# One table window less on ScalarE: tanh moved beside a silu, and the slots of a software pipeline set anew

### Which function is being tuned?

```python
def ssm(hidden):                       # one sequence
    h = layernorm(hidden) * norm_w + norm_b
    x, z = split(h @ in_proj_w.T)
    x = silu(causal_conv(x, conv_w) + conv_b)
    dt, B, C = split(x @ x_proj_w.T)
    dt = softplus(dt @ dt_proj_w.T + dt_proj_b)
    for t in tokens:                   # the scan
        state = exp(dt[t] * A) * state + dt[t] * x[t] * B[t]
        y[t] = (state * C[t]).sum(-1)
    return (y + x * D) * silu(z) @ out_proj_w.T + hidden

def ffn(x):                            # x = layernorm(hidden + ssm(hidden))
    m = k0 * x[t-1] + k1 * x[t] + k2 * x[t+1]
    paths = (m @ W1 + b1) @ W2 + b2    # 9 paths
    scores = tanh(m @ Wo1 + bo1) @ Wo2 + bo2
    return layernorm(x + paths[argmax(scores)])
# the end: layernorm(x + ffn(x))
```

### What does the change do?

The windows were the slots of silu of x (q = 1, 13, 29, 45) and of the first three groups' tanh (q = 43, 59, 75), seven in all. Now a tanh whose slot lies at most 4 slots ahead of a silu's is taken in that one's window: the first group's, 43 to 45. The other groups' stay, and six windows are left. The tables of slots, the banks of the last group and `MIXW` (the slot in which GpSimd prepares the path masks' columns and the scaled first weights) are set anew as well. Slots of one table move by 1 or 2, some of the last group by up to 10.

```diff
--- before.py
+++ after.py
@@ -56,18 +56,18 @@
 
 
 
-BEFORE = dict(TRANSPOSE=-24, PROJ_XA=-21, PROJ_XB=-21, SILU=-19, PROJ_DBL=-19, PROJ_DT=-18, SOFT=-15, POOL_SOFT=-13,
+BEFORE = dict(TRANSPOSE=-25, PROJ_XA=-22, PROJ_XB=-21, SILU=-19, PROJ_DBL=-19, PROJ_DT=-18, SOFT=-14, POOL_SOFT=-12,
               PROJ_Z=-13, PROJ_B=-7, XD=-19, PARTS=-17, Z_ACT=-12, TR_ACT=-24)
-PAST = dict(X1B=7, GATE0=-5, GATE1=2, OUT0=2, OUT=2, STAT1=5, ROOT1=5, NORM1=6, X1T=4, MIX=6, HB=11, HA=13,
-            HA_ACT=14, SCORES=13, CHOOSE=14, CHOICE=15, CHOICE8=16, KEEP=17, DVE_KEEP=18, SECOND0=20, SECOND=20,
-            STAT2=24, ROOT2=25, NORM2=26, ROOT3=37, NORM3=39, OUT3=38, X1T_ACT=6, MIX_ACT=9)
-
-NEAR = dict(X1B=10, GATE0=-6, GATE1=2, OUT0=2, OUT=3, STAT1=3, ROOT1=3, NORM1=7, X1T=4, MIX=10, HB=11, HA=12,
-            HA_ACT=13, SCORES=13, CHOOSE=13, CHOICE=14, CHOICE8=14, KEEP=17, DVE_KEEP=17, SECOND0=19, SECOND=19,
-            STAT2=23, ROOT2=25, NORM2=26, ROOT3=32, NORM3=27, OUT3=33, X1T_ACT=8, MIX_ACT=10)
-LAST = dict(X1B=9, GATE0=-7, GATE1=1, OUT0=2, OUT=2, STAT1=3, ROOT1=1, NORM1=6, X1T=14, TABLE=14, HB=15, HA=19,
-            HA_ACT=29, SCORES=17, CHOOSE=17, CHOICE=22, CHOICE8=29, KEEP=23, DVE_KEEP=19, SECOND0=15, SECOND=39,
-            STAT2=20, ROOT2=30, NORM2=26, ROOT3=36, NORM3=27, OUT3=26, X1T_ACT=6)
+PAST = dict(X1B=9, GATE0=-5, GATE1=2, OUT0=2, OUT=2, STAT1=5, ROOT1=5, NORM1=6, X1T=4, MIX=7, HB=11, HA=13,
+            HA_ACT=14, SCORES=12, CHOOSE=14, CHOICE=15, CHOICE8=15, KEEP=17, DVE_KEEP=17, SECOND0=20, SECOND=20,
+            STAT2=24, ROOT2=25, NORM2=26, ROOT3=37, NORM3=39, OUT3=38, X1T_ACT=6, MIX_ACT=10)
+
+NEAR = dict(X1B=8, GATE0=-6, GATE1=2, OUT0=3, OUT=3, STAT1=3, ROOT1=4, NORM1=7, X1T=4, MIX=10, HB=11, HA=12,
+            HA_ACT=12, SCORES=13, CHOOSE=13, CHOICE=14, CHOICE8=14, KEEP=17, DVE_KEEP=17, SECOND0=19, SECOND=19,
+            STAT2=24, ROOT2=28, NORM2=25, ROOT3=33, NORM3=33, OUT3=34, X1T_ACT=8, MIX_ACT=11)
+LAST = dict(X1B=9, GATE0=-7, GATE1=1, OUT0=2, OUT=2, STAT1=3, ROOT1=-2, NORM1=4, X1T=10, TABLE=15, HB=15, HA=19,
+            HA_ACT=25, SCORES=17, CHOOSE=17, CHOICE=22, CHOICE8=30, KEEP=27, DVE_KEEP=18, SECOND0=15, SECOND=49,
+            STAT2=25, ROOT2=31, NORM2=27, ROOT3=35, NORM3=30, OUT3=28, X1T_ACT=7)
 
 FIRST_B = 4
 
@@ -75,11 +75,11 @@
 LATE = 4
 STEPS = UNITS + 1 + max(*LAST.values(), max(NEAR.values()) - 2 * W) // 2
 
-LASTBANK = dict(out=6, HB=5, HA0=5, scores=2, choice=2, MA0=4, MB=2, Y=3)
+LASTBANK = dict(out=3, HB=4, HA0=5, scores=2, choice=2, MA0=4, MB=2, Y=3)
 BANK = dict(transpose=1, x=0, dbl=1, dt=1, z=0, out=1, x1t=1, mix=1, HB=1, HA0=0, HA1=1, scores=1, choice=0, MA0=1,
             MA1=1, MB=0, Y=0)
 
-MIXW = 46
+MIXW = 49
 PROLOGUE = [("transpose", 0, 0), ("xa", 0, 0), ("xb", 0, 1), ("dbl", 0, 0), ("transpose", 1, 1), ("x", 1, 0),
             ("z", 0, 1)]
 
@@ -959,7 +959,14 @@
                          ).then_inc(free_sem("choice", c), 1)
 
             last_group = FFNS[-1]
-            windows = sorted({before(c, "SILU") for c in range(1, NC)} | {past(c, "HB") for c in FFNS[:-1]})
+            loads = {before(c, "SILU") for c in range(1, NC)}
+
+            def hidden_window(c):
+
+                near = [w for w in loads if 0 <= w - past(c, "HB") <= 4]
+                return min(near) if near else past(c, "HB")
+
+            windows = sorted(loads | {hidden_window(c) for c in FFNS[:-1]})
 
             def z_window(c):
 
@@ -971,7 +978,7 @@
                     return
                 table("silu_and_others")
                 for c in FFNS[:-1]:
-                    if q == past(c, "HB"):
+                    if q == hidden_window(c):
                         copy_last_hidden(c)
                 for c in range(1, NC):
                     if q == before(c, "SILU"):
```

### What does the profiler show before the change?

One profiled execution on the slowest core, in us unless ns is written; L12 is line 12 of the kernel. 1 busy time (PEld: TensorE's weight loads), 2 busy tenths in 40 slices (PEclk: granted clock), 3 DMA queues, 4 the chain that ended last, 5 costly groups with the idle time before them and its releaser, 6 DMA issues.

```text
span 191.8 us, 2646 instructions; the slowest of 8 cores (186.5 to 191.8 us)
## 1 busy us (share of the span) xinstructions
PE 148.6 (77%) x766; PEld 92.2 (48%) x766; DVE 149.6 (78%) x254; ACT 129.9 (68%) x315; POOL 129.5 (68%) x106
## 2 busy tenths in 40 slices
PE   6866979798455799747898744999978998869740
PEld 2335956475341366343446422765342576529620
DVE  4387798976799999399996779997997499982533
ACT  4345878896967584986679794146988067954942
POOL 0347235995889999979999997959987638410000
PEclk9999995658856557865578675588865585855875
DMA  4605381499857970265980011572000000000100
GB/s 72 194 0 137 90 209 52 114 172 214 194 139 184 185 189 0 75 91 124 215 195 1 3 47 37 94 127 44 0 0 0 3 0 27 2 3 2 41 27 14
DMA packets 10000, 15.91 MB, mean 83 GB/s; under 512 B 2561, under 2 KB 7297, under 8 KB 9986
## 3 DMA queue, kind: packets, MB, share of 16 engines
q1 hardware_dynamic: 9986, 15.75, 36.9%
HBM read 13.15 MB, written 2.59 MB: 82 GB/s over the span
## 4 chain that ended last, share of the span: by engine, by line
PE 29%; ACT 20%; DVE 18%; issue 11%; POOL 11%; DMA 6%; SPq 3%; DVEq 0%; POOLq 0%; ACTq 0%
DVE st L1257 7%; ACT dec L902 6%; PE bank L509 5%; POOL yc L1087 4%; DMA bc_rep<-bc_rows 4%; PE by_bank L603 4%; POOL st L1066 4%; PE bank L621 3%; DMA head<-in_head 2%; ACT L972 2%; DVE sp_t L1180 2%; ACT L985 2%; PE bank L549 2%; PE bank L617 2%; SPq L443 2%
## 5 line engine op out<-in xcount | busy, mean ns | idle before, releaser
L1257 DVE TENSOR_TENSOR_SCAN st<-dec,st 128x996 f32<-128x996 f32 (+2 forms) x40 | 73.9, 1858 | 10.1 <-ACT dec L902 10.0
L1087 POOL TENSOR_TENSOR yc<-st,bc_rep 128x992 f32<-128x992 f32 (+2 forms) x39 | 70.5, 1814 | 15.6 <-DVE st L1257 15.5
L902 ACT ACTIVATE dec<-dt_rep,head 128x248 f32<-128x248 f32 (+2 forms) x156 | 58.7, 421 | 11.1 <-DVE st L1257 11.1
L1066 POOL TENSOR_TENSOR st<-du_rep,bc_rep 128x992 f32<-128x992 f32 (+2 forms) x18 | 35.5, 1974 | 0.6 <-DMA bc_rep<-bc_rows 0.6
L603 PE MATMUL by_bank<-yc,mid 128*32 128x248 f32 (+2 forms) x320 | 30.0, 466 | 1.5 <-POOL yc L1087 1.5
L1240 DVE TENSOR_TENSOR st<-du_rep,by_bank 128x992 f32<-128x992 f32 (+2 forms) x18 | 18.1, 1004 | 2.8 <-DMA du_rep<-du_rows 2.8
L509 PE MATMUL bank<-ht,wcx 128*128 128x248 f32 (+1 forms) x64 | 18.3, 458 | 0.0
L509 PEld LDWEIGHTS bank<-ht,wcx 128*128 128x128 f32 x64 | 14.9, 258 | 3.7 <-issue 1.5
L603 PEld LDWEIGHTS by_bank<-yc,mid 128*32 128x32 f32 x320 | 8.7, 130 | 14.4 <-issue 7.6
L911 ACT ACTIVATE rs<-mv,eps 128x2 f32<-128x2 f32 (+2 forms) x14 | 4.1, 291 | 15.9 <-DVE mv L1278 10.4
L621 PE MATMUL bank<-tail,zs 128*128 128x128 f32 (+1 forms) x36 | 9.4, 403 | 3.5 <-DVE zs L1265 3.5
(11 more groups left out here) (182 smaller groups left out, 267.8 us busy)
## 6 DMA issues: line engine op xcount, KB each, us to landing
dt_rep<-dt_rows SPq DMA_DIRECT2D x24, 124.0 KB, 4.3
du_rep<-du_rows SPq DMA_DIRECT2D x24, 124.0 KB, 4.8
bc_rep<-bc_rows SPq DMA_DIRECT2D x12, 186.0 KB, 4.5
tail<-in_tail SPq DMA_DIRECT2D x1, 800.0 KB, 5.1
dt_rows<-dtv SPq DMA_DIRECT2D x6, 124.0 KB, 1.8
du_rows<-duv SPq DMA_DIRECT2D x6, 124.0 KB, 1.8
bc_rep<-bc_rows SPq DMA_DIRECT2D x4, 156.0 KB, 3.4
dt_rep<-dt_rows SPq DMA_DIRECT2D x8, 62.0 KB, 3.3
```

The costliest lines, as they stand in the source:

```text
L902: last = activate(cols[:, j, 1:], times[:, j, :], ACT.Exp, scale=a_cols[:, J * k + j, n:n + 1])
L1066: tt(segments(s)[:, :, 1:], replicas(du_rep, c)[:, :, k, :], bc_of(c)[:, 0, n, :].unsqueeze(1).broadcast_to([P, J, CH[c]]), ALU.mult).then ...
L1087: tt(products_of(s), segments(s)[:, :, 1:], bc_of(c)[:, 1, n, :].unsqueeze(1).broadcast_to([P, J, CH[c]]), ALU.mult).then_inc(cmul_done, 1)
L1257: nc.vector.tensor_tensor_scan(states, dec[s % 2][:, 0:size], states, 0.0, ALU.mult, ALU.add).then_inc(scan_done, 1)
```

### What were the times without the change?

| | before |
|---|---|
| time, median of 3 runs (lowest to highest) | 192.62 us (192.14 to 192.87) |
| profiled execution: time, span of the slowest core | 193.9 us, 191.8 us |
| spans of the 8 cores | 186.5 to 191.8 us |
| PE, DVE busy | 148.6, 149.6 us |
| ACT, POOL busy | 129.9, 129.5 us |
| table loads in the windows (L972, L985) | 7 + 7, 9.0 + 9.0 us |

### What was predicted before the run?

Around 95 to 112 us VectorE's scan was taken to set the pace, with ScalarE's decays falling behind. Terms of -2.0 + 0.3 to 1.0 + 0.7 - 0.6, about -1.4 us, gave 191.1 us, range 189.0 to 193.0 us.

### What happened to the run time?

Run time went up by 1.3%.

The kernel after takes 195.04 us (median of 4 runs, 194.82 to 195.30) against 192.38 us (192.02 to 192.87). The ratio is 1.0131, with a 95% interval of 1.0096 to 1.0166: slower by 1.3%. The forecast was 191.1 us, faster. (Medians here are over all runs; ratios leave disturbed runs out and are taken against the kernel before on the same chip, so where the two differ the ratio counts.)

A forecast was written before the change was run, and what follows sets the result against it.

The forecast's parts named there:

- About 2 us of the 2.56 saved on ScalarE should reach the end.: Around 95 to 112 us, merging windows removes two ScalarE table loads (2.56 us); about 2 us shortens the kernel.
- the stretch of 6.0 busy microseconds in 6.0: GpSimd is busy 6.0 of 6.0 us from 100 to 106 us, so part of the 2.56 us gain goes.
- The softplus moves behind a product with B; the first rows go out 0.7 us later.: Second chunk's VectorE softplus starts near 33.4 instead of 31.46 us; rows it feeds perhaps 0.7 us later.
- a size that "shrinks" by itself: In the second chunk's softplus on VectorE, one 1.45 us pass was expected to shrink despite the later start.
- VectorE may wait about 1 us for the late mask columns.: Mask columns and scaled weights come at q = 49, beside the masks reading them; VectorE may wait about 1 us.
- A transpose ahead of a sum gives back 0.6 us.: Among the early effects of the retuned constants, a transpose ahead of a sum returns about 0.6 us.
- The other side: Early 0.7 us delay and 2 us mask wait add up, saved loads queue on full GpSimd: 193.3 us; slower, chance 0.12.

### Why was the prediction wrong?

**The main cause: the two slots of softplus, GpSimd's above all, moved by one.** The kernel after took 195.04 us against 192.38 (ratio 1.0131), where 191.1 us was forecast. The change moved GpSimd's softplus sum from 13 to 12 slots ahead of its chunk, and VectorE's softplus from 15 to 14. At the new slot GpSimd runs one more product with B (2.3 us) before it stops to wait for softplus. VectorE's softplus pass, which reads two operands from SBUF, gets through late while GpSimd has work: in chunk 3 it took 6.01 us instead of 0.65 us on core 6, ending 0.53 us after GpSimd's last product, and it and its second pass together 6.84 instead of 3.15 us. The scan stands behind them. (That is one core; in the mean of all eight, the step with this pass grew from 5.8 to 7.5 us.) Moving the two slots alone in the kernel before cost 2.3% (196.46 us, ratio 1.0232), GpSimd's alone 2.5% (1.0247), VectorE's alone nothing (0.9994). Putting both back in the kernel after took its ratio from 1.0131 to 0.9956. Either one alone put back there won little: 1.0107 for VectorE's, 1.0102 for GpSimd's. So the cost comes from the order of both engines' work, and only the pair accounts for the loss.

**"About 2 us of the 2.56 saved on ScalarE should reach the end."** The size was about right for this kernel: with its slots, taking the windows apart again cost 2.15 us by the medians (197.19 against 195.04) and 2.9 us by the ratios (1.0282 against 1.0131). The step from scan 23 to scan 24 (of 40, counted from 0) shrank from 6.5 to 3.6 us. But it was right by circumstance. With the merge alone in the kernel before, nothing was left (ratio 1.0047, interval 0.9998 to 1.0096): 3.0 us won there, 2.6 us lost in the next step, where the softplus pass took 6.5 us, held up by GpSimd's products, which 3.2 us of weights had pushed back. With those weights moved behind the softplus, the merge and that move together gave 1.7% (188.65 us). So a full GpSimd did take the gain, as the stretch of 6.0 busy microseconds in 6.0 hinted, but through one pass of VectorE, and only as long as work without a deadline stood ahead of that pass.

**"The softplus moves behind a product with B; the first rows go out 0.7 us later."** This is the step that failed: the term of +0.7 us, and with it GpSimd's moved slot, which the forecast put at nothing. I read the moved slots as a shift of one start time, in chunk 1 alone. That cost nothing: from scan 0 to scan 8 it takes 26.4 us in both kernels. In the steps in which the softplus of chunks 2, 3 and 4 is made, which I did not look at, the kernel after is 1.1, 1.7 and 0.7 us longer (the second of these behind four scans that are 1.2 us shorter). The mark was in a row that I quoted: a pass over 128x248 took 1.45 us at 31.46 us, and I took it as a size that "shrinks" by itself, without asking why the same instruction over the same shape took 0.41 us at 33.41 us. GpSimd's row beside it has the answer, as its product ended at 32.63 us and the pass at 32.91 us:

```profile
31.24 1.39 POOL L1087 TENSOR_TENSOR yc<-st,bc_rep 128x624 f32<-128x624 f32 x1 [1.20 <-DVE st L1257]
...
33.41 0.41 DVE L1180 SCALAR_TENSOR_TENSOR sp_t<-sp_t,sp_y 128x248 f32<-128x248 f32 x1
```

The page gave no warning either, since a pass held up like that is booked as busy: VectorE's sum on the slowest core rose only from 149.6 to 150.4 us.

**"VectorE may wait about 1 us for the late mask columns."** It waited 0.72 us for the masks' bank on core 2 and 0.94 us on core 0. About right, and small.

**"A transpose ahead of a sum gives back 0.6 us."** From scan 12 to 16 the kernel after is 1.2 us faster (13.5 against 14.7), but the next step is 1.7 us longer. With both softplus slots put back and the transposes left where the change had them, scans 12 to 17 took 20.5 us, as in the kernel before (14.7 + 5.8). So no gain of the transposes is left at the end of the step. They were not run alone, and no row of the trace had been given for the 0.6 us.

**The other side.** I gave slower by over 0.5% a chance of 0.12 and 193.3 us, with a saved load turning into a queue of GpSimd. The queue was the right suspect, but the price was taken from a late mask and a late row, and not from a pass that stands still behind it.

**What stays open.** Over scans 28 to 38 the granted clock fell to 0.50 on some cores of the kernel after, and three of them took 35.0 to 35.7 us instead of 31.6; the two slowest are among them. With both slots moved in the kernel before, three cores took 35 us there too, and with both put back in the kernel after, one took 35.8 us. So part of what the slots cost on the slowest core may be this clock; no run separates the two. Apart from the two of softplus, the retuned slots (up to 6 in chunk 3's group, up to 10 in the last) were only tried all together. From scan 38 to 39 the kernel after loses 1.3 us and wins 0.6 us behind it. In the trace two copies of the hidden layer (0.82 us) now stand between the halves of the last decays. This was not tried by itself.

The Trainium skill, page "SBUF — State Buffer", section "Who interferes with whom", says that a VectorE instruction with two SBUF inputs contends with a GpSimd instruction that reads SBUF, and that one with at most one SBUF input, outside the two-port modes, does not. For GpSimd's products the traces agree with both: the softplus passes took 0.65 to 6.8 us over the same elements (128x496), while scans and gate products, which read one operand from PSUM, kept to 2.23 us and 0.4 us in the midst of GpSimd's products. For GpSimd's scaled weights they do not, though these read SBUF too: a softplus pass that began beside them took its 0.40 us. The measurement decides: the weights cost time by pushing the products back, and it is the products that hold a pass up.

### What carries over to other kernels?

Before moving a slot on one of two engines that meet at SBUF, list what the other engine has in its program between its last wait and its next one: an elementwise pass with two SBUF operands may stand for all the products in it, so place such a pass where the other engine stops, or stop the other engine first. Look at the longest and the shortest duration of one instruction over the same shape; if they differ several times over, it is waiting, and no view of waits will say so. Work without a deadline, like the scaled weights here, belongs behind such a meeting point: with the windows merged, moving it by 7 slots took the kernel from 192.97 to 188.65 us, more than the saved table loads (2.56 us).

### What did the runs show of the hardware?

- A held-up pass does not always get its turn when the GpSimd instruction ends that was running as it arrived. In the kernel after, on core 0, it did: it started at 80.39 us, ended at 81.58 us, and GpSimd's next product was stretched from 2.11 to 2.55 us. On cores 2, 3, 6 and 7 it stood for 5.03 to 6.01 us, past two further products. The Trainium skill ("SBUF — State Buffer", section "SBUF: two separate sides") says that whichever starts first holds the shared ports "for the whole instruction". Core 0's stretched product agrees with it; on the four others the waiting side was passed over twice.
- The scaled weights do not hold a pass up, the products do. In the eleven profiled kernels on all cores, 214 first softplus passes of the later chunks began with more than 0.2 us of a GpSimd product left, and every one took longer than its 0.40 us (128x248) or 0.65 us (128x496). The 19 that began beside the scaled weights (TENSOR_SCALAR) took 0.39 to 0.42 us, and 15 of them ended before that instruction did. Core 0 of the kernel after with both softplus slots put back:

```profile
110.33 3.23 POOL L1152 TENSOR_SCALAR w1m<-tail,head 128x320 f32<-128x320 f32 x3
...
112.91 0.40 DVE L1187 SCALAR_TENSOR_TENSOR sp_t<-sp_t,sp_y 128x248 f32<-128x248 f32 x1
```

- A held-up first pass ended 0.53 to 0.54 us (128x496) or 0.27 to 0.28 us (128x248) after the end of a GpSimd product, in all 214 cases.
- A scan that comes earlier can leave the whole step no shorter: with the window merged alone, the scan ahead of the softplus on core 2 waited 0.16 us for its decays instead of 4.06 us, and the pass behind it still ended only when GpSimd had run dry.
